# Tables on ScalarE's queue, the sign on GpSimd, the first rotations' plain halves in PSUM

## The edit

The loads of the tables, of the row mask and of the lambdas move from SyncE's to ScalarE's queue. The lambda product and sum move ahead of the first rotations on VectorE. The three operations that make the sign move from VectorE to GpSimd, ahead of the pairs. In the first five items the product of the plain half is written back into PSUM, by an operation of its own, and the add reads it there; a projection now waits for the add of the item that had its bank, not for the rotation. One matmul is added to those that keep TensorE busy at the start, and one after the first projection.

```diff
+    IN_PSUM = 5
...
     def sync(sp):
         load(sp, 0)
         load_x(sp, 0)
         load(sp, 1)
-        sp.dma_start(trig[:, :, :], inp["trig"]).then_inc(const_in, 16)
-        sp.dma_start(row_mask[:, :], inp["row_mask"]).then_inc(const_in, 16)
         load(sp, 2)
         load_x(sp, 1)
 
+    def act_load(act):
+        act.dma_start(lam_in[:, :, :].rearrange("p a d -> p (a d)"), inp["lambdas"].partition_broadcast(P))\
+            .then_inc(lam_in_done, 16)
+        act.dma_start(trig[:, :, :], inp["trig"]).then_inc(const_in, 16)
+        act.dma_start(row_mask[:, :], inp["row_mask"]).then_inc(const_in, 16)
+
     def sync_rest(sp):
-        sp.dma_start(lam_in[:, :, :].rearrange("p a d -> p (a d)"), inp["lambdas"].partition_broadcast(P))\
-            .then_inc(lam_in_done, 16)
...
     def rotate(dve, i):
...
-        nc.vector.tensor_tensor(rot[:, i % 2, :, :], proj_ps[i % 2][:, 0:2 * T].rearrange("p (a t) -> p a t", a=2),
-                                trig[:, :, :], ALU.mult).then_inc(roped, 1)
+        if i < IN_PSUM:
+            plain, partner = proj_ps[i % 2][:, 0:T], proj_ps[i % 2][:, T:2 * T]
+            nc.vector.tensor_tensor(rot[:, i % 2, 1, :], partner, trig[:, 1, :], ALU.mult)
+            nc.vector.tensor_tensor(plain, plain, trig[:, 0, :], ALU.mult).then_inc(roped, 1)
+        else:
+            nc.vector.tensor_tensor(rot[:, i % 2, :, :], proj_ps[i % 2][:, 0:2 * T].rearrange("p (a t) -> p a t", a=2),
+                                    trig[:, :, :], ALU.mult).then_inc(roped, 1)
 
     def add(dve, i):
...
-        nc.vector.tensor_tensor(out, rot[:, i % 2, 0, :], rot[:, i % 2, 1, :], ALU.add).then_inc(added, 1)
+        plain = proj_ps[i % 2][:, 0:T] if i < IN_PSUM else rot[:, i % 2, 0, :]
+        nc.vector.tensor_tensor(out, plain, rot[:, i % 2, 1, :], ALU.add).then_inc(added, 1)
...
-    def dve_sign(dve):
+    def pool_sign(pool):
...    # the same three operations, nc.gpsimd for nc.vector
...
     def project(pe, i):
...
         if i >= 2:
-            pe.wait_ge(roped, i - 1)
+            pe.wait_ge(added, i - 1)
...
     def project_values(pe):
-        pe.wait_ge(roped, ITEMS)
+        pe.wait_ge(added, ITEMS)
...
         @block.gpsimd
             pr["pool_const"](pool)
+            pr["pool_sign"](pool)
...
         @block.scalar
+            pr["act_load"](act)
             pr["act"](act)
...
         @block.vector
             nc.vector.memset(env["ones"][:, :], 1.0).then_inc(env["ones_set"], 1)
+            pr["dve_lambda"](dve)
             pr["dve_first"](dve)
-            pr["dve_lambda"](dve)
             for k in range(h0["units"] + 2):
                 h0["dve_max"](dve, k)
-                if k == 0:
-                    pr["dve_sign"](dve)
...
         @block.tensor
-            keep_clock(6)
-            for i in range(pr["early"]):
+            keep_clock(7)
+            pr["project"](pe, 0)
+            keep_clock(1)
+            for i in range(1, pr["early"]):
                 pr["project"](pe, i)
```

## What the kernel has to compute

```python
q1, q2 = (q[..., :DH], q[..., DH:]); k1, k2 = (k[..., :DH], k[..., DH:])      # DH = 16, H = 16, KV = 4
q1, q2, k1, k2 = (_rope(z, cos, sin) for z in (q1, q2, k1, k2))
s1 = einsum('bhtd,bhsd->bhts', q1, k1) * scale + mask                         # T = 128
s2 = einsum('bhtd,bhsd->bhts', q2, k2) * scale + mask
a1, a2 = softmax(s1), softmax(s2)
lam = exp(sum(lambda_q1 * lambda_k1)) - exp(sum(lambda_q2 * lambda_k2)) + LAMBDA_INIT
out = einsum('bhts,bhsd->bhtd', a1 - lam * a2, v)                             # then group norm, @ Wo
x = layernorm(x + out)
x = layernorm(x + convolution(ctx, ctx, x)) # pairs of context channels, convolved over T
...
```

## Baseline

| | |
|---|---|
| time, median of 3 runs | 222.65 us (219.87 to 223.39) |
| profiled execution | 222.06 us, its slowest core's span 220.2 us |
| spans of the 8 cores | 214.0 to 220.2 us |
| busy shares of the span | PE 89%, DVE 76%, POOL 53%, ACT 49% |
| chain that ended last | PE 45%, DVE 21%, DMA 16%, issue 7%, POOL 5% |

### Profiler output for the unedited kernel

One profiled execution on the slowest core, in us unless ns is written; L12 is line 12 of the kernel. 1 busy time (PEld: TensorE's weight loads), 2 busy tenths in 40 slices (PEclk: granted clock), 3 DMA queues, 4 the chain that ended last, 5 costly groups with the idle time before them and its releaser, 6 DMA issues.

```text
span 220.2 us, 4137 instructions; the slowest of 8 cores (214.0 to 220.2 us)
## 1 busy us (share of the span) xinstructions
PE 196.0 (89%) x1352; PEld 170.8 (78%) x1352; DVE 168.0 (76%) x396; ACT 108.8 (49%) x363; POOL 117.7 (53%) x127
## 2 busy tenths in 40 slices
PE   7697999998979899999898979999999998677780
PEld 6563756575969899998787979999999997655760
DVE  0379489885568448838958899899998877699874
ACT  2006858887632163318333867867867754141020
POOL 3086366774480539609924277587686842156221
PEclk9998599999999999999999999999999999889998
DMA  5693899000468940796800516997986000000001
GB/s 116 159 230 63 200 246 364 4 0 3 149 229 205 358 190 1 154 235 195 269 35 0 193 56 181 326 241 209 327 213 222 1 3 1 0 0 3 0 0 48
DMA packets 19845, 29.90 MB, mean 136 GB/s; under 512 B 3024, under 2 KB 9456, under 8 KB 19824
## 3 DMA queue, kind: packets, MB, share of 16 engines
q1 hardware_dynamic: 19824, 29.64, 46.7%
HBM read 29.34 MB, written 0.29 MB: 135 GB/s over the span
## 4 chain that ended last, share of the span: by engine, by line
PE 45%; DVE 21%; DMA 16%; issue 7%; POOL 5%; SPq 3%; ACT 1%; DVEq 0%; ACTq 0%
DMA a_wv_raw<-in_a_wv 9%; PE scores L92 9%; PE scores L468 4%; PE bank L325 4%; DMA m_w_raw<-in_m_w 4%; PE bank L719 3%; DMA p_w<-in_a_w 3%; PE scores L81 3%; DVE X L144 2%; PE bank L1371 2%; PE bank L976 2%; DVE a_w_full L1111 2%; POOL ln_rstd L172 2%; PE scores L613 2%; PE scores L692 2%
## 5 line engine op out<-in xcount | busy, mean ns | idle before, releaser
L400 ACT ACTIVATE a_probs<-scores,a_negmax 128x128 f32<-128x128 f32 x64 | 22.5, 378 | 7.5 <-DVE a_negmax L407 7.5
L819 POOL TENSOR_TENSOR m_w_lo<-m_w_raw,m_w_hi 128x1024 fp32r<-128x1024 f32 x8 | 19.0, 2374 | 10.9 <-ACT m_w_hi L811 10.4
L390 POOL TENSOR_TENSOR a_scaled<-a_probs,a_factor 128x1024 f32<-128x1024 f32 x8 | 17.5, 2182 | 12.1 <-DVE a_factor L437 12.1
L1136 POOL TENSOR_TENSOR a_w_lo<-a_w_full,a_w_hi 128x512 fp32r<-128x512 f32 x16 | 21.3, 1332 | 3.7 <-ACT a_w_hi L1126 3.7
L172 POOL TENSOR_TENSOR ln_rstd<-ln_var_eps,minus_half 128x1 f32<-128x1 f32 x12 | 6.9, 585 | 29.1 <-DVE ln_var_eps L132 29.1
L1208 POOL TENSOR_TENSOR a_normed<-a_probs,a_recip 128x256 f32<-128x256 f32 x16 | 11.4, 711 | 18.7 <-DVE a_recip L1269 18.7
L1229 ACT ACTIVATE a_probs<-scores,a_negmax 128x128 f32<-128x128 f32 x32 | 11.5, 363 | 15.5 <-DVE a_negmax L1258 15.5
L1111 DVE TENSOR_TENSOR a_w_full<-a_w_raw 128x512 f32<-128x512 f32 x16 | 18.9, 1180 | 0.3 <-DMA a_w_raw<-in_a_w 0.3
L1865 PE MATMUL scores<-ones 128*128 128x128 f32 x110 | 17.1, 308 | 1.1 <-DVE ones L2014 1.1
L325 PEld LDWEIGHTS bank<-p_xT,p_w 128*128 128x128 f32 x80 | 13.6, 259 | 5.4 <-DMA p_w<-in_a_w 3.1
L325 PE MATMUL bank<-p_xT,p_w 128*128 128x128 f32 x80 | 15.6, 360 | 2.3 <-DMA p_w<-in_a_w 1.6
(11 more groups left out here) (241 smaller groups left out, 613.3 us busy)
## 6 DMA issues: line engine op xcount, KB each, us to landing
a_w_raw<-in_a_w SPq DMA_DIRECT2D x16, 512.0 KB, 5.6
m_w_raw<-in_m_w SPq DMA_DIRECT2D x8, 512.0 KB, 8.4
a_wv_raw<-in_a_wv SPq DMA_DIRECT2D x8, 512.0 KB, 6.5
a_o_raw<-in_a_wo SPq DMA_DIRECT2D x16, 256.0 KB, 4.2
c_toep<-c_rows_dram SPq DMA_DIRECT2D x1, 2048.0 KB, 14.0
m_w_down<-in_m_down SPq DMA_DIRECT2D x8, 256.0 KB, 6.3
p_w<-in_a_w SPq DMA_DIRECT2D x5, 256.0 KB, 7.1
n_wo<-in_a_wo SPq DMA_DIRECT2D x1, 512.0 KB, 4.1
```

Source lines behind the costliest of these rows:

```text
L390: nc.gpsimd.tensor_tensor(scaled[:, u % 2, :, :], probs[:, u % 3, :, :], factor[:, u % 2, :].unsqueeze(2).broadcast_to([P, R, T]), ALU.mult)\
L400: nc.scalar.activation(probs[:, k % 3, r, :], s_all[k % 2][:, r * T:(r + 1) * T], ACT.Exp, bias=negmax[:, k % 2, r:r + 1], accum_out=sums[ ...
L819: nc.gpsimd.tensor_tensor(w_lo[:, e % RING, :, :], w_raw[:, e % RAW, :, :], w_hi[:, e % RING, :, :].bitcast(F32), ALU.subtract).then_inc(w ...
L1136: nc.gpsimd.tensor_tensor(w_lo[:, h % RING, :, :], w_full[:, h % 2, :, :], w_hi[:, h % RING, :, :].bitcast(F32), ALU.subtract).then_inc(wl ...
```

## On the chip

Faster: a run takes 0.6% less time than it did.

| | before | after |
|---|---|---|
| time, median of 20 runs each | 222.71 us | 220.82 us |
| ratio after to before | | 0.994, 95% interval 0.9913 to 0.9967 |
| span of the slowest core in the profile | 220.2 us | 217.9 us |
| first projection starts, 8 cores | 4.1 to 5.2 us | 7.8 to 10.7 us |
| fourth unit's scores start, 8 cores | 23.3 to 27.4 us | 22.4 to 25.8 us |

The change wins 0.6%, 1.3 us by the ratio (the medians of all 20 runs lie 1.9 us apart), where 4.4 us were forecast.

The account below looks back on a forecast made before the run. VectorE, held up by GpSimd, was taken to pace the first 28 us, TensorE the units after. An earlier third unit (1.4 us) and a kept clock (3.0 us) gave 222.65 - 4.4 = 218.2 us, range 215.5 to 221.2.

Parts of the forecast that it names:

- the step that failed: At the start, loads of tables and lambdas leave the queue that carries the weights; counted as nothing, 0 us.
- The other side: At the start, the added queue delays first weights 1 to 2 us, TensorE idles and loses clock: 224 us; no separate chance.
- The waits of VectorE on GpSimd: First 28 us: lambda product (1.89 us) and sign (1.84 us) leave this stretch; adds (1.15 us) read PSUM, not held up.
- The clock: TensorE, 20.51 to 27.56 us: hardly idle beforehand, its clock stays up; work takes 4.0 instead of 7.05 us, 3.0 us gained.
- The third unit's start: First layer: the third unit's scores begin about 1.4 us earlier than 20.51 us, near 19.1 us, after the first exponentials.
- The extra operation: VectorE, five rotations: one small added operation each, estimated at 0.2 us from the 0.29 us add.
- The gain reaches the end: After the start, TensorE bounds the units and later loads wait for freed buffers; the 4.4 us should survive nearly whole.

## Looking back

### Why the prediction was wrong

- **The main cause, and the step that failed.** The prediction said of the loads on ScalarE's queue "I count nothing for that". They cost most of the gain. Put into the kernel before by themselves, the moved loads raised the time by 2.3% (1.7 to 2.9%), 5.1 us. The rest of the change, with all loads left where they were, lowered it by 2.0% (1.2 to 2.8%), 4.5 us. Both together gave 0.6%, 1.3 us, so in the whole change the loads cost 4.5 - 1.3 = 3.2 us (some 1.3 to 5.1 us, estimated from the two intervals). That is less than 5.1 us; a part of the difference is seen in the traces: with the adds reading PSUM, only the key mask of VectorE's work is held up under the convolution's pairs that GpSimd multiplies, and that on four cores. That the time still lies within the predicted range, 215.5 to 221.2 us, is the width of the range and not a right account of the loads. In the profiles the first projection slipped from 4.1 to 5.2 us on the eight cores to 7.8 to 10.7 us.
- **Which load.** For the late first tokens not the queue by itself and not the 128 KB of tables in the main, but the lambdas, 32 KB: with them alone on ScalarE's queue the first projection came at 6.3 to 10.2 us, with the tables and the mask alone there at 4.8 to 6.5 us. The load reads the same 256 bytes 128 times, once for each partition. With 128 equal rows in memory, and nothing else changed, it landed in 3.6 instead of 6.3 us on the slowest core, the first projection came at 4.8 to 7.0 us, and the time was 1.5% (0.8 to 2.3%) below the kernel before instead of 0.6%. The time does not hang on the lambdas alone: with only the lambdas left on ScalarE's queue it was 1.6% below the kernel before (ratio 0.9775 to 0.9905) although the first tokens stayed late. In the kernel before the same load stood behind the loads that TensorE waits for first. The Trainium skill, DMA: Bandwidth & Descriptors, "Issuing engines are not separate DMA queues", says that loads started by several engines interleave on the same 16 DMA engines, and that starting them on several saves only the time of issuing. The traces agree: even with 128 addresses the first projection came up to 2.1 us later than the 4.9 us of the kernel with all loads in their old places.
- **The other side was named, but too small.** The prediction's strongest way to a slower kernel was that the added queue makes the first weights land 1 to 2 us later. The first projection came 2.9 to 5.7 us later, core by core. The result was not slower all the same, since what this delay costs and what the rest wins do not exclude each other.
- **The waits of VectorE on GpSimd: right, but for one that came new.** An add of 128 columns beside the pairs went from 1.15 to 0.29 us, the product of the lambdas from 1.89 to 0.19 us. On four of the eight cores the late start put the key mask, which still reads SBUF alone, under the pairs: it took 1.72 to 1.98 instead of 0.42 us. With the loads moved but the adds unchanged, three VectorE operations took 2.00, 2.01 and 3.56 us, each until a GpSimd instruction ended. The Trainium skill, SBUF — State Buffer, "Summary: rules for kernel authors", states it as a rule: when VectorE has two SBUF inputs and GpSimd reads SBUF, the one that comes second blocks until the first is done. These rows agree, and so does the cure: with one input in PSUM the add was not held up.
- **The clock: right in size, misplaced in time.** The prediction had the work from the third unit's scores to the fourth's fall from 7.05 to 4.0 us. It took 4.03 us, at a granted clock of 1.00 instead of 0.51. The 3.0 us were those of the slowest core: from the start of the one unit's scores to the start of the other's, five cores of the kernel before took 6.0 to 6.9 us and the other three 3.8 us. And the late tokens left TensorE idle from 4.4 to 10.7 us, and the first eight projection matmuls then took 2.05 us at a granted clock of 0.50, where three cores of the kernel before took 1.13 us.
- **The third unit's start: wrong by the loads.** It was to come 1.4 us earlier than 20.5 us, and came at 21.9 us on the slowest core. With the loads in their old places it came at 18.9 us on the slowest core, 15.5 to 18.9 us on all.
- **The extra operation: oversized.** It was put at 0.2 us for each rotation. From the first rotation operation to the end of the add it took 0.82 us (12.78 to 13.60) against 0.75 us before (8.54 to 9.29): 0.07 us more, as the operations overlap.
- **The gain reaches the end: right.** From the fourth unit's scores to the end the profiled core took 192.8 us before, 192.1 us after, and 193.1 us with the loads in their old places.

What stays open: why reads of one address are slow, how the 3.2 us divide between the lambdas and the tables, and how much of the remaining delay with 128 addresses is due to which.

### What to carry to other kernels

A load that is small in bytes can be the dearest of the first loads; look at its time to landing, and at what its neighbours' time to landing does, before moving it ahead of them. Broadcast a small vector to all partitions behind the loads that the start waits for, or keep it in memory as one row for each partition. When VectorE and GpSimd work side by side, give VectorE at most one input in SBUF and the other in PSUM, or finish its small operations before GpSimd's long ones begin.

### What was not expected of the hardware

A load of 128 pieces of 256 bytes from one address slowed the loads beside it: between 2.5 and 5.5 us the slowest core moved 135 GB/s with the DMA engines 0.60 busy, and 207 GB/s at 0.86 with the same pieces from 128 addresses; no core reached 176 GB/s with the one address, and none fell below 207 with the 128. A late start also makes the waits on GpSimd worse: with the loads alone moved, the first add, the key mask and the second add, 1.0 us of work, took 7.6 us, because they had slid under the pairs.
